# A transformer block on eight cores: one place in the ring of the two score slots is passed over

### Which function is being tuned?

```python
h1 = _ln(x, n1_g, n1_b)
x = _attn(h1, h1, q1, k1, v1, o1_w, o1_b, heads) + x        # self attention
h2 = _ln(x, n2_g, n2_b)
x = _attn(h2, context, q2, k2, v2, o2_w, o2_b, heads) + x   # cross attention
h3 = _ln(x, n3_g, n3_b)
proj = h3 @ ff_w1 + ff_b1
a, g = jnp.split(proj, 2, axis=-1)
ff = a * jax.nn.gelu(g, approximate=False) @ ff_w2 + ff_b2
return ff + x

def _attn(x, ctx, wq, wk, wv, wo, bo, heads):
    ...
    sim = jnp.einsum('bhid,bhjd->bhij', q, k) * scale
    a = jax.nn.softmax(sim, axis=-1)
    out = jnp.einsum('bhij,bhjd->bhid', a, v)
    ...
    return out @ wo + bo
```

### What does the change do?

A use that nobody makes, ("skip", 0), is put into the list ahead of ("tr", 2), in steps that have a feed-forward part. It belongs to the stream QKV, so it counts only where the step also has QKV work: steps 2 to 6 of a core. Its freeing event is that of ("mt", 0), the turned row maxima. In those steps the list then has 36 uses: ("mt", 0) stays in slot 0, nothing is written to slot 1 for the skipped place, ("tr", 2) stands in slot 0 and ("st", 0) in slot 1. The next step begins at slot 0 as before. No instruction is added or taken away.

```diff
@@ -278,6 +278,9 @@
             for m in range(5, NM + 1):
                 units += max_units(m)
                 if m == TR2_AT:
+                    if FFN in on:
+
+                        units += [(("skip", 0), QKV, mt_row[0], 1)]
                     units += [(("tr", 2), CROSS, tr_lo[2], 1)]
                     if SELF not in on:
                         units += values_use
```

### Where does the old version spend its time?

One profiled execution on the slowest core, in us unless ns is written; L12 is line 12 of the kernel. 1 busy time (PEld: TensorE's weight loads), 2 busy tenths in 40 slices (PEclk: granted clock), 3 DMA queues, 4 the chain that ended last, 5 costly groups with the idle time before them and its releaser, 6 DMA issues.

```text
span 761.6 us, 17094 instructions; the slowest of 8 cores (751.0 to 761.6 us)
## 1 busy us (share of the span) xinstructions
PE 599.9 (79%) x5754; PEld 423.3 (56%) x5754; DVE 486.6 (64%) x1017; ACT 309.2 (41%) x449; POOL 185.2 (24%) x189
## 2 busy tenths in 40 slices
PE   1666754585548999899888988898899888987887
PEld 0542332343224577467746774677467636864776
DVE  4748776557674679577957795778578656542421
ACT  0214612462216523643374246434643563425232
POOL 5017003401330133014301330133023203321321
PEclk9965955687668999899999998999899999998879
DMA  8641120104000301040104010401040111001000
GB/s 260 230 139 30 40 54 17 31 11 97 17 26 7 93 14 49 19 96 18 43 21 102 20 32 20 101 22 32 20 103 10 41 24 32 27 19 24 1 19 17
DMA packets 35891, 37.69 MB, mean 49 GB/s; under 512 B 10728, under 2 KB 31760, under 8 KB 35296
## 3 DMA queue, kind: packets, MB, share of 16 engines
q1 hardware_dynamic: 33408, 26.94, 14.3%
q10 hardware_dynamic: 2400, 9.67, 3.9%
HBM read 14.21 MB, written 2.62 MB: 22 GB/s over the span
## 4 chain that ended last, share of the span: by engine, by line
PE 60%; DVE 18%; issue 9%; ACT 6%; DMA 3%; SPq 2%; POOL 1%; DVEq 1%; ACTq 0%; POOLq 0%
PE ps L981 34%; PE ps L1207 7%; PE ps L1110 5%; DVE m_q L1677 4%; PE ps L1073 2%; PE ps L974 2%; ACT probs L788 2%; PE ps L1032 2%; PE ps L920 2%; SPq L395 2%; PE ps L1054 2%; PE ps L1084 1%; PE ps L1122 1%; DMA probs<-in_v 1%; DVE rec L1701 1%
## 5 line engine op out<-in xcount | busy, mean ns | idle before, releaser
L981 PE MATMUL ps<-ah,w 128*128 128x256 f16 x960 | 158.6, 279 | 4.2 <-DVE ah L1602 2.3
L601 POOL TENSOR_TENSOR ff_l<-ff_g,ff_h 128x256 fp32r<-128x256 f32 x80 | 60.6, 757 | 324.8 <-ACT ff_h L824 324.6
L981 PEld LDWEIGHTS ps<-ah,w 128*128 128x128 f16 x960 | 96.0, 100 | 27.2 <-issue 13.4
L788 ACT ACTIVATE probs<-ps,sc 128x1024 f32<-128x1024 f32 x80 | 85.6, 1111 | 43.2 <-PE ps L1073 42.9
L1677 DVE TENSOR_REDUCE m_q<-ps 128x4 f32<-128x1024 f32 x80 | 94.2, 1214 | 8.0 <-PE ps L1032 7.9
L981 PE MATMUL ps<-al,w 128*128 128x256 f16 x320 | 89.3, 279 | 0.0
L814 ACT ACTIVATE ff_g<-ps,cvec,sc 128x256 f32<-128x256 f32 x80 | 45.0, 563 | 100.7 <-PE ps L981 97.5
L1728 DVE SCALAR_TENSOR_TENSOR ff_g<-ps,cvec,ff_g 128x256 f32<-128x256 f32 x80 | 38.5, 481 | 57.4 <-ACT ff_g L814 54.9
L824 ACT ACTIVATE ff_h<-ff_g 128x256 fp32r<-128x256 f32 x80 | 33.3, 416 | 99.4 <-DVE ff_g L1728 91.5
L1032 PE MATMUL ps<-k,q 63*128 63x256 f16 x320 | 34.8, 312 | 41.6 <-DVE m_q L1677 24.0
L1207 PE MATMUL ps<-w_h,ff_h 128*128 128x320 f32 x160 | 56.9, 356 | 10.3 <-POOL ff_l L601 10.3
(11 more groups left out here) (179 smaller groups left out, 1258.6 us busy)
## 6 DMA issues: line engine op xcount, KB each, us to landing
w<-in_w ACTq DMA_DIRECT2D x3, 1152.0 KB, 23.6
o_c<-o_raw SPq DMA_DIRECT2D x16, 192.0 KB, 3.7
x_in<-in_x SPq DMA_DIRECT2D x8, 320.0 KB, 2.9
out<-late SPq DMA_DIRECT2D x8, 320.0 KB, 2.2
q<-qk_h SPq DMA_DIRECT2D x16, 128.0 KB, 2.1
o_c<-o_raw SPq DMA_DIRECT2D x16, 128.0 KB, 3.7
q<-q_h SPq DMA_DIRECT2D x16, 128.0 KB, 2.1
k<-qk_h SPq DMA_DIRECT2D x14, 128.0 KB, 2.3
```

Of the source, the lines that this page charges most:

```text
L601: nc.gpsimd.tensor_tensor(ff_l[:, m % 2], ff_g[:, m % 2], ff_h[:, m % 2].bitcast(f32), ALU.subtract).then_inc(ffl_done.sem, 1)
L788: nc.scalar.activation(probs[:, T % NP, :], flat[s][:, :], ACT.Exp, scale=sc[:, E1:E1 + 1]).then_inc(exp_done[0].sem, 1)
L981: last = mm(dst, lhs, rhs, start=(n == 0), stop=(n == len(pairs) - 1))
```

### How long did it take before?

| | before |
|---|---|
| device time, median of 2 runs | 762.58 us (761.34 to 763.83) |
| time of the profiled execution | 763.1 us |
| span of its slowest core (core 2) | 761.6 us |
| spans of all cores | 751.0 to 761.6 us |
| PE busy | 599.9 us (79%) |
| DVE busy | 486.6 us (64%) |
| ACT busy | 309.2 us (41%) |
| POOL busy | 185.2 us (24%) |
| chain that ended last | PE 60%, DVE 18%, issue 9%, ACT 6%, DMA 3% |

### Faster or slower?

Run time stayed within half a per cent, down by 0.42%.

| | before | changed |
|---|---|---|
| device time, median | 762.11 us (21 runs) | 758.40 us (22 runs) |
| ratio of the times | | 0.9958, 95% interval 0.9943 to 0.9974 |
| time of the profiled execution | 763.1 us | 759.47 us |
| span of its slowest core | 761.6 us (core 2) | 757.9 us (core 0) |
| PE / DVE / ACT busy | 599.9 / 486.6 / 309.2 us | 596.6 / 486.6 / 308.6 us |

The kernel became 0.42% faster, 762.11 x 0.0042 = 3.2 us, with 1.2 us of uncertainty to either side. (The medians are over all runs; the ratios, and the means further down, leave out the few in which a die ran some per cent slower.) The lines of `kernel.py` stand three lower than before: L1076 is the score product that was L1073, L791 the exponentials that were L788, L743 the high half of transposes that was L740.

A forecast was written before the change was run, and what follows sets the result against it. The prediction took ScalarE's exponentials to bound the work at a step boundary. From 0 to 0.05 us at the boundary read and at most 2.2 us over five, it took 0.5 us: 762.1 us, range 759.0 to 764.6 us.

The forecast's parts named there:

- which engine the second exponentials waited for: At the boundary read, ScalarE was taken as busy until 382.30 us, so exponentials start no sooner; gain there 0 to 0.05 us.
- one boundary read for all five: One step boundary's 0.44 us of TensorE idle time before the second score block was multiplied by five, giving 2.2 us.
- no term for the clock: The forecast's sum held only waits and idle time at step boundaries; it gave TensorE's granted clock no size.
- The wait: At a step boundary, TensorE's second score block no longer waits for running exponentials and begins some 0.4 us sooner.
- The feared turn, a late VectorE: VectorE releases the transposes' slot late, delaying the second block 1.1 us at each of five boundaries: 768.1 us.
- the whole idle time as an upper bound: At the five boundaries changed, the gain was at most TensorE's idle time before the second block, 2.2 us.

### Why was the prediction wrong?

The prediction said 762.1 us, 0.5 us less than the 762.6 us then measured for the kernel before, with 759.0 to 764.6 us; the kernel took 758.4 us against 762.11, ratio 0.9958 (0.9943 to 0.9974). The main cause of the gain: TensorE no longer waits, at the start of five steps, for the exponentials of the first score block before it makes the second. With the new slots kept and only that wait put back the kernel took 762.89 us beside 761.58 us for the kernel before, ratio 1.0021 (1.0007 to 1.0035), the whole gain lost. The gain has two parts of about the same size: earlier exponentials, 1.44 us by the traces, and, by an estimate from the mean clock, 1.2 us from a TensorE clock that stays at 2.4 GHz for longer. The prediction failed in three steps: which engine the second exponentials waited for, one boundary read for all five, and no term for the clock.

**The wait was found rightly, and what takes its place too.** The prediction said that the second block could start right behind TensorE's transposes, since VectorE had released the other slot by then. So it does: the idle 0.44 us in front of it are gone. The feared turn, a late VectorE, didn't come: the second exponentials start sooner, not later, at every boundary of all eight cores.

**"The second block was ready before ScalarE was; so the exponentials start no sooner" was wrong, by 0.15 us at each of four boundaries.** The prediction took ScalarE for the limit, since its row ahead, the high half of the transposes, ended at 382.30 us and the exponentials started at 382.35. But the second block ended only at 382.15 us and the exponentials followed 0.20 us behind it, the same distance as at the last boundary (606.67 and 606.87 us), where ScalarE stood idle and waited for the block. ScalarE could have started sooner: where one of its rows follows another without a wait, it starts about 0.11 us before the row ahead ends (381.50 against 380.51 + 1.10 = 381.61), so a gap of 0.05 us is already a wait. In the changed kernel the block ends 0.56 us ahead of the exponentials, and they start 0.69 us after the start of the row ahead instead of 0.85 us.

**Five boundaries taken as alike was the larger miss in the sum.** One boundary was read and stood for all five, its idle time too: 5 x 0.44 = 2.2 us, where the traces have 4 x 0.44 + 1.17 = 2.9 us. The last of the five has no transposes of a further batch, so ScalarE had nothing to do between the first and the second exponentials but wait 0.75 us for the score block. There the start came 0.84 us sooner. With 4 x 0.15 us that gives 1.44 us, where the prediction took 0.5 us; the change made for that last boundary alone took 759.19 us, with a ratio (0.9975, 0.9943 to 1.0006) too wide to size it by time.

**The clock had no term.** The prediction put the whole idle time as an upper bound on the gain. Such a bound holds only while the idle time costs nothing but itself. In the kernel before TensorE's granted clock fell from 2.4 to 1.2 GHz behind 32 of the 40 boundaries of its eight cores, 2.1 to 5.2 us after the first exponentials, and the longest single idle stretch of TensorE in the 8 us ahead of any of these falls was 1.3 us. With the idle stretch filled in the kernel before by matmuls that nobody reads, and the exponentials just as late (1.84 us from start to start), the kernel took 759.76 us, ratio 0.9979 (0.9968 to 0.9989), and the mean clock of its cores was 0.8982 against 0.8929. So less idle time in front of the second block is worth time through the clock alone. The clearest place is the last boundary: 6.4 us a core at 1.2 GHz behind it in the kernel before, 0.9 us with its idle stretch filled, 2.6 us in the changed kernel. In the changed kernel the mean clock is 0.8960; at 3.93 us for 0.01 of clock, fitted over all runs, that is 1.2 us. The Trainium skill, "TensorE: Matmul & The Clock Gate", Part 1, says that a hardware monitor sets TensorE's clock by how busy it has been recently, and that activity releases the throttle. The kernel with the filling matmuls agrees: work that has no other effect raised the mean granted clock from 0.8929 to 0.8982.

What a fall costs shows in steps of the same kind. In the profiled executions with 1.84 us from start to start at the second boundary (the kernel before, the one with filling matmuls and the one changed at the last boundary alone, eight cores each), eleven steps behind it without time at 1.2 GHz in their first 12 us took 73.3 us on average (first exponentials of one batch to those of the next), six with 3.4 us of it took 74.5 us and seven with 6.8 us took 74.8 us.

**What stays open.** The two parts sum to 1.4 + 1.2 = 2.6 us, close to the 2.5 us by which the mean core span fell. The ratio of device times, set by the slowest core, gives 3.2 us with 1.2 us of uncertainty; whether the slowest core gains more than the mean one was not settled. The mean spans and clocks of the changed kernel and of the kernel before come from different times, between which the kernel before itself moved from 762.11 to 761.58 us, so the 1.2 us of clock carry an uncertainty of about half a microsecond. That filling the idle stretch raises the clock was shown on the kernel before; that the same thing raises it in the changed kernel is read from its mean clock and its shorter stretches at 1.2 GHz. Whether the 0.44 us at the first four boundaries have a part in it is not shown: the time at 1.2 GHz behind them was 12.8 to 18.3 us a core in the kernels that kept these stretches and 11.5 to 14.1 us in those without, with standard errors up to 2.0 us.

### What carries over to other kernels?

Where two buffers take turns and every period begins with the same one, count the uses in one period: with an odd count the last use of one period and the first of the next share a buffer, and that one wait comes back in every period, whatever the alternation within it. Before calling an engine the limit, look at when its input was finished as well as when the engine was free. Read each kind of boundary by itself before multiplying, since the last ones of a pipeline lack work that hides the wait elsewhere. And price an idle stretch of TensorE by the granted clock behind it too: here, by estimate, about as much came from the clock (1.2 us) as from the earlier work (1.44 us).

### What did the hardware show that was not expected?

- An idle stretch of only 1.17 us mattered for the clock. With it filled by matmuls the time at 1.2 GHz behind it fell from 6.4 to 0.9 us a core; in two other kernels that left it or lengthened it, it was 6.0 and 5.5 us.
- Useless matmuls made the kernel 0.21% faster (0.9979, 0.9968 to 0.9989).
- A second semaphore wait of TensorE, on the release of a slot that had come well before, came with 0.11 us: 1.95 us from start to start, where one wait gave 1.84 us. The waits themselves were not varied any further.
- A ScalarE row that waits for nothing starts about 0.11 us before the row ahead of it ends (381.50 against 381.61 us).
- The second exponentials started 0.20 us after the end of their score block wherever that block was what they waited for (382.15 and 382.35 us, 606.67 and 606.87 us).
